# Memory of its own for the start of the second attention, with its first batch ordered apart

**Profile.** The page is one execution under the profiler, slowest core; times in us unless marked ns, Lnnn a source line. Parts: engine busy times, 40 slices in busy tenths (PEclk is TensorE's granted clock), DMA queues, the critical chain, the costliest instruction groups (busy, mean ns, idle before and its releaser), DMA issues.

```text
span 638.8 us, 11625 instructions
## 1 busy us (share of the span) xinstructions
PE 525.1 (82%) x4068; PEld 444.1 (70%) x4068; DVE 381.6 (60%) x946; ACT 366.7 (57%) x810; POOL 298.2 (47%) x370
## 2 busy tenths in 40 slices
PE   2989889999889963673778677989899898898977
PEld 1888888888878863533556446859587686776767
DVE  3564685546646657573335475586767858685354
ACT  3757757657465654130543284765949576565743
POOL 3164257151645154683520773755837364313244
PEclk9999999999989998655989667999999999999999
DMA  6910004265145642949779319137090644400000
GB/s 190 315 37 17 1 27 125 78 193 165 61 140 187 193 133 77 171 140 153 220 225 162 109 44 140 34 62 106 3 127 25 80 72 55 65 1 19 18 1 33
DMA packets 45597, 63.94 MB, mean 100 GB/s; under 512 B 6114, under 2 KB 31844, under 8 KB 45540
## 3 DMA queue, kind: packets, MB, share of 16 engines
q1 hardware_dynamic: 44004, 59.01, 40.2%
q0 software_dynamic: 1536, 4.20, 2.6%
HBM read 33.76 MB, written 12.45 MB: 72 GB/s over the span
## 4 chain that ended last, share of the span: by engine, by line
PE 38%; ACT 15%; DVE 13%; POOL 11%; issue 10%; DMA 9%; SPq 4%; POOLq 0%; DVEq 0%; ACTq 0%
PE psum L317 8%; PE psum L318 7%; PE psum L319 7%; DMA xs<-slots_d 5%; PE psum L502 3%; PE psum L439 3%; ACT PT L1030 3%; PE psum L324 2%; PE psum L491 2%; PE psum L476 2%; ACT xn L882 2%; POOL slots_d L1978 2%; DMA stage<-mats_d 2%; DVE mpad L1567 1%; DMA y_d<-ys 1%
## 5 line engine op out<-in xcount | busy, mean ns | idle before, releaser
L1567 DVE TENSOR_REDUCE mpad<-psum 128x2 f32<-128x512 f32 x128 | 84.1, 685 | 48.6 <-PE psum L476 39.3
L1030 ACT ACTIVATE PT<-psum 128x512 f32<-128x512 f32 x128 | 72.1, 593 | 16.2 <-PE psum L491 16.0
L1951 POOL TENSOR_TENSOR wA<-stage,wA 128x512 fp32r<-128x512 f32 x32 | 41.0, 1283 | 76.6 <-ACT wA L1072 74.8
L476 PE MATMUL psum<-st 96*128 96x256 bf16 x256 | 51.6, 300 | 20.4 <-DVE mpad L1567 14.4
L1897 POOL TENSOR_SCALAR nm<-mv 128x2 f32<-128x2 f32 x32 | 8.1, 252 | 112.2 <-DVE mv L1367 111.4
L1634 DVE SCALAR_TENSOR_TENSOR xall<-psum,gat,xall 128x256 f32<-128x256 f32 x112 | 47.8, 476 | 15.9 <-PE psum L319 15.6
L491 PE MATMUL psum<-st 99*128 99x256 bf16 x256 | 48.2, 289 | 8.2 <-ACT PT L1030 6.2
L476 PEld LDWEIGHTS psum<-st 96*128 96x128 bf16 x256 | 19.9, 103 | 37.6 <-DVE mpad L1567 23.9
L439 PE MATMUL psum<-wt,xsT 128*128 128x256 f32 x148 | 40.6, 403 | 5.5 <-ACT xsT L987 5.5
L1063 ACT ACTIVATE stage<-psum 128x512 f32<-128x512 f32 x32 | 19.1, 598 | 42.8 <-PE psum L319 42.4
L317 PE MATMUL psum<-wB,wA 128*128 128x256 f32 x128 | 40.1, 313 | 0.6 <-DVE xall L1634 0.6
(11 more groups left out here) (243 smaller groups left out, 1872.1 us busy)
## 6 DMA issues: line engine op xcount, KB each, us to landing
wt<-exp_d SPq DMA_DIRECT2D x37, 384.0 KB
st<-parts SPq DMA_DIRECT2D x96, 128.0 KB
stage<-mats_d SPq DMA_DIRECT2D x21, 256.0 KB, 4.0
xs<-slots_d SPq DMA_DIRECT2D x37, 128.0 KB, 3.2
y_d<-ys SPq DMA_DIRECT2D x37, 128.0 KB, 3.5
cx<-ctx_d SPq DMA_DIRECT2D x16, 256.0 KB, 3.3
qr<-qp SPq DMA_DIRECT2D x16, 256.0 KB
slots_d<-ys SPq DMA_DIRECT2D x2, 1664.0 KB, 11.3
```

What stands on the lines that cost most here:

```text
L476: last = e.matmul(o[:, t * 256:(t + 1) * 256], s[0:96, 0, h, t * 128:(t + 1) * 128], s[0:96, 1, h, :], start=True, stop=True)
L1030: e.activation(flat(PT[:, n % 6, :, :]), ps("ST", b, h), ACT.Exp, scale=0.25).then_inc(a_ST, 1)
L1567: e.tensor_reduce(mpad[:, :, h:h + 1], ps("max", b, h).rearrange("p (a n) -> p a n", a=2), AX, ALU.max, negate=True).then_inc(v_max, 1)
L1951: e.tensor_tensor(hlo[:, i, :], stage[:, n % 4, :], hh[:, i, :].bitcast(F32), ALU.subtract).then_inc(h_lo, 1)
```

**Timings so far.**

- Median of the runs: 643.41 us
- Profiled execution: 640.1 us, span 638.8 us, mean granted clock 0.933
- PE busy: 525.1 us (82%)
- VectorE busy: 381.6 us (60%)
- ScalarE busy: 366.7 us (57%)
- GpSimd busy: 298.2 us (47%)
- Chain that ended last: PE 38%, ACT 15%, DVE 13%, POOL 11%, issue 10%, DMA 9%

**Reference program.**

```python
x = x + tanh(g_xattn[0]) * _L0_xattn_ref(_layernorm(x), ctx, ...)   # 2 softmaxes of 256x256, gate
x = x + tanh(g_ffn[0])   * _L0_ffn_ref(_layernorm(x), ...)          # top 1 of 8, sparse
x = x + tanh(g_xattn[1]) * _L1_xattn_ref(_layernorm(x), ctx, ctx, ...)  # 16 heads of 16, rope
x = x + tanh(g_ffn[1])   * _L1_ffn_ref(_layernorm(x), ...)          # top 2 of 8, all experts computed
```

**Modification.** C's first buffers (`qp`, `qr`, `parts`, the first `vv`, the first stacked matrix `st0`, `mpad`) move to addresses that no buffer of A uses, and `wq`, `wk`, `wv` to `wC`, a place of their own; the second stacked matrix and most others still lie on A's. Room comes from dropping the separate `bo` buffers (they use rows of `ys`), the unused half of `wr`, the second `x2` and half of the DMA scratch. The waits that guarded the old overlaps go or move. The layer norms and the context of A and C are counted in one list of turns. C's batch 0 has its own place in each engine's order, and the loop has one turn more; all five orders are new.

```diff
+TURNS = [(name, b) for name in "AC" for b in range(NB)]
+AT = {u: i for i, u in enumerate(TURNS)}
...
+        wC = [sb(f"wC{i}", [128, 3, 512], F32R) for i in range(2)]
...
-                reg, k = (wA, i) if i < 8 else ((wA, i - 9) if i < 13 else (wB, i - 13))
+                reg, k = (wA, i) if i < 8 else ((wC, i - 9) if i < 12 else ((wA, 3) if n == "wo" else (wB, i - 13)))
...
-        x2 = [s1(f"x2{i}", [128, 2, 256]) for i in range(2)]
+        x2 = s1("x2", [128, 2, 256])
...
+        vv = [None] + [sb(f"vv{i}", [128, 2, H, 32]) for i in (1, 2)]
+        st_ = [None, sb("st1", [99, 2, H, 256], BF16)]
...
+        sb("gap", [128, 112])
+
+
+        qp = sb("qp", [128, 2, 2, 256])
+        qr = sb("qr", [128, 2, 2, 256])
+        parts = sb("parts", [128, 2, 3, 2, 256], BF16)
+        vv[0] = sb("vv0", [128, 2, H, 32])
+        st_[0] = sb("st0", [99, 2, H, 256], BF16)
+        mpad = sb("mpad", [128, 2, 128])
...
-                if n in ("wq", "wk", "wv", "wo"):
+                if n == "wo":
                     w.wait_ge(t_proj, 6 * NB)
...
             def st0_init():
+                e.memset(st_[0][96:99, 1, :, :], 1.0).then_inc(v_st0, 1)
+
+            def st1_init():
+                w.wait_ge(t_sc, 2 * NB)
                 w.wait_ge(t_PV, 2 * NB)
-                w.wait_ge(t_gate, NB)
-                e.memset(st_[0][96:99, 1, :, :], 1.0).then_inc(v_st0, 1)
-
-            def st1_init():
-                w.wait_ge(t_gate, NB)
-                w.wait_ge(t_mix, NB)
-                w.wait_ge(t_top["B"], NB)
                 e.memset(st_[1][96:99, 1, :, :], 1.0).then_inc(v_st1, 1)
...
             def mpad_init():
-                w.wait_ge(t_top["B"], NB)
-                w.wait_ge(t_mix, NB)
                 e.memset(mpad[:, :, :], 0.0).then_inc(p_mpad, 1)
...
-            for k in range(-1, NB + 13):
+            for k in range(-1, NB + 14):
...
+                if k == 7:
+                    c_qk(0, "all")
```

**Effect.** New time over old: 0.9621, so faster.

The kernel after takes 619.39 us (median of 4 runs, 617.43 to 620.89) against 644.51 us of the kernel before in the same job (639.31 to 646.37): ratio 0.9621, 95% interval 0.9556 to 0.9686. The profiled execution took 617.43 us, span 616.1 us.

What follows compares the result with a forecast made beforehand. The prediction took PE as the bound before and after the junction, but not at it. About 12 us from fills and waits plus 4 us from the clock gave 643 - 16 = 627 us, between 608 and 645.

Steps and rivals of the forecast that it cites:

- Fills and waits at the junction: Between the two layers: two memsets (6.6 us) and much of two PE waits (12 us) leave the path, overlapping, about 12 us.
- Both fills of constant rows: At the junction: VectorE's fills of the first two stacked matrices, 3.17 and 3.47 us, can leave the path.
- The two waits of PE: At the junction: PE waits 6.00 us for the second attention's first normalised tile, 5.96 us for its stacked matrix; much can leave.
- A clock that falls less far: At the junction: PE's granted clock, 0.54 in 250:300, falls less far, worth 4 us more.
- PE taken as the bound before the junction: Before and after the junction PE is the bound, working 45.94 of 50 us in 450:500.
- The case for a slower kernel, 655 us: One extra loop turn, one copy of transposed rows: eight batches and the end each lose 2 to 3 us; slower chance 0.12.
- The second layer, put at no gain: In the second layer's PE-bound stretch: the same work in another order, no gain expected.

**Why the total came out in the range and the reasons did not hold.**

The main cause of the measured gain is the new order of the pieces in the first layer (a piece is one step of one batch on one engine, such as a projection), not the memory. With that order alone, on the old memory and with the old waits, the kernel took 629.61 us against 642.4 us: 12.8 us of gain. With the first layer put back in the old order in the new kernel it took 634.96 us, so its absence costs about 15 us of the 25.

The forecast was 627 us, with 608 to 645 as the range; 619.39 us lies in it, on the fast side. That it does is in good part luck. All 16 us of the forecast gain were put at the junction, the stretch between the two layers. In the profiled executions the junction gave 3.2 us, and two stretches that were put at nothing gave 19.7 us (14.8 in the first layer, 4.9 in the second). Point by point:

- **Fills and waits at the junction, put at 12 us.** This term was mis-sized: the junction, from the last transpose of the first attention's gated sum to the last expert matmul, went from 107.4 to 104.2 us. Both fills of constant rows, of 3.17 and 3.47 us, left the chain that ends last, though only the first one's matrix had been given memory of its own. The two waits of PE, 11.96 us, fell to 6.73 us, but not through the memory: with the old waits and the old places of the fills put back in the new order, they were 6.87 us. That kernel took 619.77 us, 0.9686 of the kernel before, where the new kernel has 0.9621; the intervals overlap, and the junction was 105.8 us. PE's longest wait there, 9.8 us for the padded maxima, was not in the forecast; it too went with the order. Part of what PE won was waited away again inside the last expert group, which is ranked, scattered, loaded and computed through a chain of transfers: PE's waits for the rows of the tiles and for their transposed copies rose from 7.8 to 12.6 us. That this chain is what holds the junction is read from the chain of waits; no run shortened it.
- **A clock that falls less far, put at 4 us.** It did not happen, and no row stood behind the 4 us. In the junction the granted clock was 0.75 before and 0.74 after, a mean of stretches at 1.2 and at 2.4 GHz. PE's busy time rose there from 68.11 to 72.52 us while its idle time fell from 39.3 to 31.7 us. The matmuls of the expert tiles alone took 492 ns each there, before 427; as the stretch does not hold quite the same pieces, how much of the won idle time went into slower matmuls is not shown.
- **PE taken as the bound before the junction, and the new order there put at nothing.** This is the step that failed. The only stretch read for it lies behind the junction (450 to 500 us). In the first layer PE was busy for 171.86 of 192.40 us, and most of the missing 20.5 us were repeated waits that an order can remove: 12.1 us at two transposes and 5.6 us for the rows of expert tiles. After, PE was busy for 168.72 of 177.60 us.
- **The case for a slower kernel, 655 us.** In it the first layer loses 2 to 3 us for each batch and once more at the end, through its single copy of the transposed rows and the loop's extra turn. Nine such losses are 18 to 27 us, which gives 655 us only at their upper end and on top of the forecast gain. They do not show: with the single copy and the old order the first layer took 190.0 us, against 192.4 before. The end, where the extra turn would show, is 0.9 us longer (40.5 to 41.4 us). Faster was the right direction.
- **The second layer, put at no gain.** In the profiled executions it gained 4.9 us (212.7 to 207.8). From the last expert matmul to the last score matmul of the second attention the traces show 248.5 to 251.8 us in the four kernels with the new order of the later steps, the one with the old waits put back among them (251.2). They show 253.4 to 259.6 us in the four kernels with the old order. So this gain goes with the later order and not with the waits. It lies in PE's busy time there (225.03 us before, 219.15 after) and not in its idle time (30.3 and 30.6 us); which part of the order gives it is open.

How the order works: PE takes its pieces in program order, and one chain crosses PE three times. It runs from the gate's matmuls over the sigmoid and the gated sum on other engines to the transpose of that sum, then over residual and layer norm on other engines to the transpose of the normalised tile. Each crossing needs enough other PE work in front of it. Expert tiles apart, the old order had one projection between the gate and the first transpose and three pieces from there to the second; the new one has two projections and then three pieces, and the other engines' orders were changed with it. PE's waits at the two transposes were 12.1 us before, 2.8 us after, and 4.6 us with the new first layer on the old memory. Waits for the rows of expert tiles fell from 5.6 to 0.2 us as well, and the turns that carry tiles gave 13.3 of the first layer's 14.8 us.

Moving the first transpose alone shows what such a wait is. In the old kernel, one projection later for seven of the eight batches, the wait at it fell from 7.8 to 2.7 us and the wait at the second transpose rose from 4.3 to 12.5 us; the kernel took 648.34 us, 0.66% slower. In the new kernel, one projection earlier, 7.2 us of waiting returned and the kernel took 621.61 us, which the scatter of its runs does not separate from 619.39. That the matmuls keep their order is also what the Trainium skill says, in TensorE: Matmul & The Clock Gate, "Step-by-step: what each phase is for": only weight loads are pulled ahead. The trace agrees: a transpose that was not ready held up the projection behind it for 0.2 to 2.3 us at a time.

The Trainium skill, Perfetto Trace Analysis, "Optimization Strategy", takes a gap that repeats on the engine that should be busy throughout as a possible sign of too little SBUF or PSUM for the next tile. Here the measurement says otherwise: the repeating gap went with an order alone, on the old memory (the first layer took 180.0 us instead of 192.4).

Two more things stay open. The places of the expert tiles in the compute engines' order were not tried apart from the places of the first attention's pieces. And with the old order of the loads left in, the new first layer took 634.6 us against 645.25 us of the kernel before, a gain too near the 12.8 us with the new order of the loads to say what that order is worth.

**What to carry to other kernels.**

Cut both spans at the same events before you say where a gain lies; slices of equal time show a shifted stage as a repaired one. A stage in which the main engine is busy for 89% can still be shortened (here by 14.8 of 192.4 us), if its gaps come from one chain that crosses that engine several times; give every crossing enough work in front of it, on all engines together, since moving one consumer alone moved the wait here. Where a change brings new memory and a new order at once, put the old waits back into the new order: that shows which of the two gave the gain. Before freeing memory for an early start, ask what ends last in the stretch that the early work runs into.

**What was unexpected in the hardware's behaviour.**

Less idle time of PE at the junction did not go with a higher clock: with PE idle for 31.7 instead of 39.3 us of the stretch, the granted clock there was 0.74 instead of 0.75, while in the turns of the first layer it was 0.99 or 1.00 in both kernels.
